# A decoder layer on one core: the bias of the output projection moves from a matmul into the weight

## What was changed

The bias matmul of the output projection is dropped. ScalarE writes a second copy of the turned rows, nT = turned on + 1, ahead of onT, and the projection multiplies nT with a changed weight. onT is still made, for the residual (the turn back into scaled_bank). In the drain, VectorE writes factors (b0 - g0)/D, TensorE sums them over the weight into on_bank, VectorE adds bo/D to this row and writes g0 * Wo + row over the weight. The row bo is loaded in the head of the second stage and not in the setup, and the setup splits one bias into parts where it split two.

```diff
@@ -41,8 +41,8 @@
 K_RUNS = [(0, HI, 1), (1, HI, 2)]
 STACK_DMAS = 2 * len(Q_RUNS)
 
-NB = 2
-B_V, B_O = range(NB)
+NB = 1
+B_V = 0
 PARTS_AT = (0, 32, 64)
 
 PAIRS = H // 2
@@ -180,7 +180,7 @@
 X_OFF = -1
 
 SPARE = 48
-FIRST_LOADS, RAW_LOADS, BUFFERS = 3, 9, 2
+FIRST_LOADS, RAW_LOADS, BUFFERS = 3, 8, 2
 WF_DONE = 2 + 6 + 2 + 3 + 3 + 3
 WEIGHTS_DONE = WF_DONE + 4
 SETUP_V = WEIGHTS_DONE + 6
@@ -269,13 +269,13 @@
         wq_raw, wk_raw, wv_raw = (late[:, 2 * i * D:2 * (i + 1) * D].rearrange("p (c n) -> p c n", c=DC)
                                   for i in range(3))
         idft_raw = o_sb[:]
-        full = heads[:].rearrange("p a s h d -> p a (s h d)")
+        full = heads[:].rearrange("p a s h d -> p a (s h d)")[:, 0:NB]
         wf_raw = made[:, 0:6 * D].rearrange("p (c i n) -> p c i n", c=DC, i=3)
         abw = made[:, 6 * D:9 * D].rearrange("p (i c n) -> p i c n", i=3, c=DC)
         shift = made[:, 9 * D:12 * D].rearrange("p (i n) -> p i n", i=3)
-        rest = made[:, 12 * D:14 * D].rearrange("p (i n) -> p i n", i=NB)
-        hi = made[:, 14 * D:15 * D].bitcast(BF16).rearrange("p (i n) -> p i n", i=NB)
-        mid = made[:, 15 * D:16 * D].bitcast(BF16).rearrange("p (i n) -> p i n", i=NB)
+        rest = made[:, 12 * D:13 * D].rearrange("p (i n) -> p i n", i=NB)
+        hi = made[:, 14 * D:15 * D].bitcast(BF16)[:, 0:D].rearrange("p (i n) -> p i n", i=NB)
+        mid = made[:, 15 * D:16 * D].bitcast(BF16)[:, 0:D].rearrange("p (i n) -> p i n", i=NB)
         row_sums = oT[:, 0, 0, 0:3 * DC].rearrange("p (i c) -> p i c", i=3)
         ab_left = oT[:, 0, 1, 0:3 * DC].rearrange("p (i c) -> p i c", i=3)
 
...
@@ -514,7 +515,6 @@
                     for dst, src in ((wk_raw, wk), (idft_raw, idft), (wq_raw, wq), (wv_raw, wv)):
                         load_weight(dst, src, raw_in)
                     sp.dma_start(w.cols[:], columns).then_inc(raw_in, 16)
-                    sp.dma_start(full[:, B_O], rows[1].partition_broadcast(P)).then_inc(raw_in, 16)
                     sp.dma_start(full[:, B_V], rows[0].partition_broadcast(P)).then_inc(raw_in, 16)
                     sp.dma_start(w.vec[:], rows[4:6].partition_broadcast(P)).then_inc(raw_in, 16)
                     sp.dma_start(w.picks[:], picks).then_inc(raw_in, 16)
@@ -716,13 +716,15 @@
                                              stop=(s == ST - 1), skip_group_check=True)
                     last.then_inc(pv_done[g], 1)
                 if half == 1 and st.i is None and st.t - off == B - 1:
+                    ffn.tensor(pe, head=True)
+
+            def step(st):
+                exp_scores(st, 7, 5)
+                if st.i is None and st.t == B + 4:
                     pe.wait_ge(o_set, B)
                     pe.wait_ge(v_done, B)
                     pe.wait_ge(mT_done, B)
-                    ffn.tensor(pe, head=True)
-
-            def step(st):
-                exp_scores(st, 7, 5)
+                    ffn.sums(pe)
                 max_scores(st, 3, 3)
                 piece(st, "spec_q")
                 piece(st, "turn_g")
@@ -1429,6 +1431,9 @@
     on, onT, gelu, o2, centred, h = old.kv_cross, old.kv, old.bound, old.unit_q, old.sums, old.g_cross
     diff, xr, xk, tanh, relu, gated = old.g_sb, old.h_sb, old.h2, old.x1, old.cT, old.x1b
     k2 = cut(old.qT, 0, DC, S)
+    nT = cut(old.q_rows[:, 2].rearrange("p s n -> p (s n)"), 0, DC, S)
+    factors = cut(old.g_odd[:].rearrange("p s n -> p (s n)"), 0, DC, P)
+    added = old.mag[:].rearrange("p s i n -> p (s i n)")[:, DC * D:(DC + 1) * D]
     small = old.kv_odd[:].rearrange("p s n -> p (s n)")
     stats = cut(small, 0, 3, ST, 6)
     moments = cut(small, 36, 3, ST, 2)
@@ -1439,19 +1444,21 @@
 
 
     wo_in, w_in, pad_set = old.aw_in[0], old.raw_in, old.buffers_set
-    WO_IN, W_IN, PAD_SET = 16 + 16, 16 * RAW_LOADS + 16 * 3, BUFFERS + 1
+    WO_IN, W_IN, PAD_SET = 16 + 2 * 16, 16 * RAW_LOADS + 16 * 3, BUFFERS + 1
     x1b_in, o_in, y_out = old.c_in, old.x_in, old.k_out
     turned = [old.pe_done[name] for name in ("turn_h", "spec_0", "spec_1", "spec_q", "turn_g", "inverse", "turn_h2",
                                              "proj_k", "proj_q", "cumsum")]
     stats_done, moments_done = old.stats_done + [old.h_done], old.moments_done + [old.h2_done]
     guard_set, var_done, rstd_done = old.guard_set + [old.mag_done], old.var_done + [old.log_done], old.rstd_done + [old.abs_done]
     neg_mean_done, shift_done = old.spec_done, old.sq_done
+    factors_set, sums_set, nT_done = turned[7:10]
     on_turned, wo_done, scaled_turned, h_turned, r_done, k_done, v_done = turned[:7]
     on_done, onT_done, gelu_done, o2_done, centred_done, x2_done = old.turned_parts
     h_done, hT_done, diff_done, xr_done = old.kv_products, old.kv_done, old.bound_done, old.unit_q_done
     xk_done, tanh_done, relu_done, k2_done = old.bound_hi, old.bound_lo, old.c_hi, old.c_lo
     gated_done, y_done = old.sums_done, old.g_products
 
+    WO_SET = B + 4 + DC
     FIRST, LOOP, STEPS, END = 0, 5, 24, B + 4
     HEAD_WEIGHTS = (((wo_sb, wo, wo_in),), ((wk, wk_t, w_in), (wr, wr_t, w_in)), ((wv, wv_t, w_in),))
     def sync(sp, head):
@@ -1479,6 +1486,8 @@
                 sp.dma_start(o[:, b], rows_of(o_dram, b)).then_inc(o_in[b], 16)
                 sp.wait_ge(old.x1_out[b], 16)
                 sp.dma_start(x1b[:, b], rows_of(x1_dram, b)).then_inc(x1b_in[b], 16)
+                if b == 0:
+                    sp.dma_start(added, w.inputs[5][1].partition_broadcast(P)).then_inc(wo_in, 16)
                 for to, source, done in HEAD_WEIGHTS[b]:
                     sp.dma_start(to, source.rearrange("(c p) n -> p c n", p=P)).then_inc(done, 16)
             return
@@ -1511,14 +1520,12 @@
             if st.live(1):
                 if st.past(1):
                     pe.wait_ge(gelu_done, st.after(1, 1))
-                pe.wait_ge(onT_done, st.after(1))
-                pe.matmul(wo_bank[:].rearrange("p (s n) -> p s n", s=ST), w.picks[:],
-                          w.bias[:, B_O].unsqueeze(1).to_broadcast([P, ST, D]), start=True, stop=False,
-                          skip_group_check=True)
-                pe.wait_ge(wo_in, WO_IN)
-                rows_times(wo_bank, onT, wo_sb, wo_done, first=False)
+                pe.wait_ge(factors_set, WO_SET)
+                pe.wait_ge(nT_done, st.after(1))
+                rows_times(wo_bank, nT, wo_sb, wo_done)
                 if st.past(1):
                     pe.wait_ge(o2_done, st.after(1, 1))
+                pe.wait_ge(onT_done, st.after(1))
                 for s in range(ST):
                     for c in range(DC):
                         last = pe.transpose(scaled_bank[:, s * D + c * P:s * D + (c + 1) * P],
@@ -1550,10 +1557,18 @@
                 rows_times(r_bank, xr, wr, r_done)
 
         if head:
+            pe.wait_ge(factors_set, B + 4)
             pe.wait_ge(on_done, B + 1)
             turn(on_bank, on, on_turned)
             return
         run_steps(pe, step, FIRST, LOOP, STEPS, END, base=B)
+
+    def sums(pe):
+        pe.wait_ge(factors_set, B + 3)
+        pe.wait_ge(wo_in, WO_IN)
+        for c in range(DC):
+            last = pe.matmul(on_bank[:, 0:D], factors[:, c], wo_sb[:, c], start=(c == 0), stop=(c == DC - 1))
+        last.then_inc(sums_set, 1)
 
     def scalar(act, head):
         def flat(a):
@@ -1602,6 +1617,12 @@
                 if st.past(0):
                     act.wait_ge(scaled_turned, st.after(0, 1))
                 act.wait_ge(on_turned, st.after(0))
+                if st.past(0):
+                    act.wait_ge(wo_done, st.after(0, 1))
+                else:
+                    act.wait_ge(old.o_added[0], B - 2)
+                    act.wait_ge(old.o_added[1], B - 2)
+                act.activation(nT[:].rearrange("p c n -> p (c n)"), on_bank[:], ACT.Identity, bias=w.one).then_inc(nT_done, 1)
                 for c in range(DC):
                     last = act.activation(onT[:, c], on_bank[:, c * S:(c + 1) * S], ACT.Identity,
                                           bias=w.b0[:, c:c + 1], scale=w.g0[:, c:c + 1])
@@ -1718,9 +1739,23 @@
 
         if head:
             v.memset(hT[:, :, 0:2], 0.0).then_inc(pad_set, 1)
+
+            left = small[:, 80:80 + DC]
+            v.tensor_tensor(left, w.b0, w.g0, ALU.subtract).then_inc(factors_set, 1)
+            v.wait_ge(factors_set, B + 1)
+            for c in range(DC):
+                v.tensor_scalar(factors[:, c], left[:, c:c + 1].to_broadcast([P, P]), 1.0 / D, None, ALU.mult) \
+                    .then_inc(factors_set, 1)
             v.wait_ge(o_in[0], Step(0, base=B).dma_after(0))
             row_stats(Step(0, base=B), 0, 0, o[:, 0])
             row_moments(Step(0, base=B), 0, 0, on_done)
+            v.wait_ge(wo_in, WO_IN)
+            v.wait_ge(sums_set, B + 1)
+            v.scalar_tensor_tensor(added, added, 1.0 / D, on_bank[:, 0:D], ALU.mult, ALU.add).then_inc(factors_set, 1)
+            v.wait_ge(factors_set, B + 4)
+            for c in range(DC):
```

(5 more changed lines are left out.)

## The computation

```python
x = x + attn(layernorm(x))                      # cumulative binding by FFT
Oh = Qh + softmax(Qh Kh^T / 4) Vh               # cross attention, 16 heads
O = layernorm(O) * g0 + b0                      # <- o, then on (plain layernorm), onT (with g0, b0)
O = O + gelu(O @ Wo + bo)                       # <- the output projection
x = x + layernorm(O) * g1 + b1
h = layernorm(x)                                # RWKV channel mix
h_prev = shift_by_one_row(h)
r = sigmoid((mu_r*h + (1-mu_r)*h_prev) @ W_r.T)
k = relu((mu_k*h + (1-mu_k)*h_prev) @ W_k.T) ** 2
x = x + r * (k @ W_v.T)
```

## Baseline

| | before |
|---|---|
| median of three runs | 1183.02 us (1181.09 to 1185.69) |
| the profiled execution's own time | 1181.41 us |
| its span | 1179.6 us |
| TensorE matmul busy | 1105.8 us (94%) |
| VectorE busy | 1013.4 us (86%) |
| ScalarE busy | 917.5 us (78%) |
| GpSimd busy | 569.8 us (48%) |
| the bias matmul of the second stage (line 1515), by its group | n_pair<-bias_rows,picks_sb, 128x512 bf16, one in each step |

### One profiled run, no edit

The page is one execution under the profiler, slowest core; times in us unless marked ns, Lnnn a source line. Parts: engine busy times, 40 slices in busy tenths (PEclk is TensorE's granted clock), DMA queues, the critical chain, the costliest instruction groups (busy, mean ns, idle before and its releaser), DMA issues. The chain is left out here.

```text
span 1179.6 us, 27998 instructions
## 1 busy us (share of the span) xinstructions
PE 1105.8 (94%) x8916; PEld 881.4 (75%) x8916; DVE 1013.4 (86%) x2335; ACT 917.5 (78%) x1483; POOL 569.8 (48%) x972
## 2 busy tenths in 40 slices
PE   6578999999999999999999999998776999999997
PEld 5467777777777787777777777776435888888886
DVE  6688999999999999999999999997425898989895
ACT  6565898888998888988889888887445676767673
POOL 1443455444554445554455545443113565656562
PEclk8798999999999999999999999999778999999999
DMA  4165575566655656655666556565431223232321
GB/s 133 45 152 135 134 179 135 138 166 149 168 148 129 154 155 159 168 131 142 158 155 179 131 135 163 140 149 151 95 111 54 82 80 107 80 107 80 107 72 46
DMA packets 135739, 150.44 MB, mean 128 GB/s; under 512 B 10112, under 2 KB 115072, under 8 KB 135680
## 3 DMA queue, kind: packets, MB, share of 16 engines
q1 hardware_dynamic: 135680, 149.70, 48.5%
HBM read 89.37 MB, written 60.29 MB: 127 GB/s over the span
## 5 line engine op out<-in xcount | busy, mean ns | idle before, releaser
L1095 DVE TENSOR_REDUCE neg_max<-n_pair 128x4 f32<-128x1024 f32 x256 | 311.3, 1216 | 43.2 <-PE n_pair L674 42.3
L791 ACT ACTIVATE probs<-t_pair 128x1024 f32<-128x1024 f32 x252 | 259.5, 1030 | 38.6 <-PE bank L714 20.8
L1371 POOL TENSOR_TENSOR o_sb<-q_rows,heads 128x256 f32<-128x256 f32 x64 | 46.7, 730 | 193.9 <-DVE heads L1110 193.9
L696 PE MATMUL t_pair<-q_stack,k_stack 51*128 51x256 f32 x1008 | 125.6, 328 | 14.4 <-ACT probs L791 8.8
L714 PE MATMUL bank<-probs,v_sb 128*32 128x256 f32 x2048 | 131.0, 398 | 0.5 <-ACT probs L791 0.5
L674 PE MATMUL n_pair<-k_stack,q_stack 48*128 48x256 f32 x1024 | 121.1, 314 | 10.6 <-DVE neg_max L1095 9.6
L696 PEld LDWEIGHTS t_pair<-q_stack,k_stack 51*128 51x128 f32 x1008 | 77.2, 189 | 55.4 <-issue 28.9
L604 PE MATMUL bank<-wf,hT 128*128 128x512 f32 x384 | 109.7, 424 | 8.8 <-DVE wf L1230 6.1
L674 PEld LDWEIGHTS n_pair<-k_stack,q_stack 48*128 48x128 f32 x1024 | 79.1, 188 | 44.1 <-issue 19.5
L1279 POOL TENSOR_TENSOR var_eps<-moments,eps_sb 128x2 f32<-128x2 f32 x64 | 17.7, 277 | 186.2 <-DVE moments L1028 186.2
L714 PEld LDWEIGHTS bank<-probs,v_sb 128*32 128x32 f32 x2048 | 59.3, 113 | 48.8 <-ACT probs L791 8.7
(11 more groups left out here) (176 smaller groups left out, 2904.2 us busy)
## 6 DMA issues: line engine op xcount, KB each, us to landing
k_scratch<-k_parts SPq DMA_DIRECT2D x32, 512.0 KB, 4.5
k_stack<-k_scratch SPq DMA_DIRECT2D x64, 256.0 KB, 4.7
q_scratch<-q_parts SPq DMA_DIRECT2D x32, 512.0 KB, 3.5
q_stack<-q_scratch SPq DMA_DIRECT2D x64, 256.0 KB, 4.3
x_sb<-in_x SPq DMA_DIRECT2D x32, 256.0 KB, 4.8
cT<-in_ctx SPq DMA_DIRECT2D x32, 256.0 KB, 4.9
k_stack<-k_scratch SPq DMA_DIRECT2D x64, 128.0 KB, 3.7
q_stack<-q_scratch SPq DMA_DIRECT2D x64, 128.0 KB, 4.9
```

Of the source, the lines that this page charges most:

```text
L696: last = pe.matmul(pair[:, 512 * c + s * S:512 * c + (s + 1) * S], k_stack[rows, r, j, s * P:(s + 1) * P], q_stack[rows, r, j], start=True ...
L791: act.activation(probs[:, 2 * (j % 4):2 * (j % 4) + 2].rearrange("p h s n -> p (h s n)"), pair[:], ACT.Exp, scale=SOFTMAX_SCALE).then_inc( ...
L1095: v.tensor_reduce(neg_max[:, st.slot(off), :, 2 * j:2 * j + 2].rearrange("p s c -> p c s"), n_pair[:].rearrange("p (c s n) -> p c s n", c= ...
L1371: pool.tensor_tensor(o_sb[:, :, cols], q_rows[:, r, :, cols], heads[:, half].rearrange("p s h d -> p s (h d)"), ALU.add) \
```

## Expected

The prediction took TensorE to set the pace in the last stage. From 1183.0 us it took 6.7 for the bias matmul and 0.5 for the first steps, added 0.2 for the drain: 1176.0 us, range 1172.5 to 1180.0.

## Measured

About level: a run takes 0.39% less time than it did.

| | before | after |
|---|---|---|
| median of 20 runs each | 1182.99 us (1177.0 to 1187.02) | 1178.14 us (1174.49 to 1180.88) |
| ratio | | 0.9961, 95% interval 0.9948 to 0.9975 |
| the profiled execution's own time | 1181.41 us | 1177.89 us |
| its span | 1179.6 us | 1176.0 us |
| TensorE matmuls | 8916 | 8888 |

The kernel became faster by 0.39%, that is 4.6 us of 1183 by the ratio (3.0 to 6.2 us by its interval). The forecast was 7.0 us. The time lies in the forecast range, but the gain stays under the 0.5% to which most of the chance had been given.

The account below looks back on a forecast made before the run.

Parts of the forecast that it names:

- The matmul is worth 0.21 us a step, 6.7 us in all: Last stage, TensorE: removing the bias matmul from each of 32 steps saves 0.21 us a step, 6.7 us.
- The new activation fits ScalarE's idle time: Each last-stage step: the added 0.60 us activation fills ScalarE's 0.60 us idle; the copy out of n_pair moves under 0.1 us.
- The slower outcome of 1195.5 us: Last-stage loop: the activation does not fit, each step lengthens by 0.39 us; slower by over 0.5% had chance 0.04.
- The first steps gain 0.5 us, as the product waits for the earlier activation only: First steps of the last stage: the output product needs only the new, earlier activation and waits 0.5 us less in all.
- The drain hides nearly all of its new work, 0.2 us lost: Drain: one short TensorE product and some 2.5 us of VectorE work are nearly all hidden, 0.2 us lost.
- The setup's lighter work counts as nothing: Setup: one load and half a bias split less, counted as nothing.
- The chances: Whole kernel: faster by over 0.5% 0.66, within 0.5% 0.30, slower by over 0.5% 0.04.

## Looking back

### Why the prediction was right in its main term and its gain too large in the sum

The main cause of the outcome is the bias matmul that is gone. It lay on TensorE's path in each step of the second stage, where TensorE is busy without a gap. With the matmul taken out and nothing else changed, the 26 steps from the sixth to the last output product took 213.83 us where they had taken 219.38, 0.213 us a step, and the kernel had 0.9938 of its time (0.9919 to 0.9957). The full change shows the same 213.83 us and had 0.9961 (0.9948 to 0.9975): 4.6 us less by the ratio, where 7.0 were forecast. Of the missing 2.4 us the traces show up to 1.0 in the drain. The cause of the rest stays open.

- *The matmul is worth 0.21 us a step, 6.7 us in all.* Right. It came from the gap in the chain of waits and not from the 0.38 us of busy time that the timeline gives for one such matmul, part of which lies over its neighbours. 32 x 0.213 is 6.8 us. The Trainium skill, "TensorE: Matmul & The Clock Gate", section "Wait — 56ns, not 53.3ns?", has 215.7 ns from start to start of matmuls of 512 columns at the full clock; the step's 0.213 us agree.
- *The new activation fits ScalarE's idle time.* Right in the loop: it took 0.67 us (0.60 had been assumed), the idle 0.60 us ahead of the copy of the turned rows vanished, and this copy began 0.12 us after the turn it needs, as before with 0.11. With this activation left out the 26 steps took 213.82 us, no less. The slower outcome of 1195.5 us, in which ScalarE would lengthen each step by 0.39 us, didn't come. Whether the activation costs something outside the loop is the open point below.
- *The first steps gain 0.5 us, as the product waits for the earlier activation only.* In the first step nothing but the matmul itself was gained: the product follows a wait of 0.99 us for VectorE before and after. In the second step it began 0.91 us after the turn's end in place of 1.64, as the bias matmul, which held the path for 0.38 us at the lower clock, is gone, and the wait is 0.35 us shorter (0.91 for 1.26). The term can't be checked by its sum. From the first to the sixth output product the time was 40.24 us before, 36.15 after, and 39.50 with the full change without the second copy; what differs most is whether the first two products ran near half clock (3.50 and 3.29 us before; 1.96 and 1.97 after).
- *The drain hides nearly all of its new work, 0.2 us lost.* This term was mis-sized in the trace that has the slow clock there. The forecast looked at VectorE's idle time and at the turn's wait for ScalarE. It did not ask what the product pushes back: it stands ahead of the last attention products, whose result ScalarE needs. At full clock the product took 1.13 us and 0.6 us of slack were left; at half clock it took 2.07 us and ScalarE waited 1.00 us. From the last but one score product to the first output product were 7.90 us without the product, 7.74 with it at full clock, 8.91 at half clock and 10.70 (887.45 to 898.15) with it done three times, where ScalarE waited 2.84 us. So 0 to 1.0 us are given back here, by the clock that the run happens to have. The times of the whole kernel don't show it: with all of the drain's work left out the kernel had 0.9954 (0.9938 to 0.9970), and with the product done three times 0.9957 (0.9941 to 0.9973).
- *The setup's lighter work counts as nothing.* No effect was seen: alone, it had 1.0008 (0.9993 to 1.0023), and with the setup put back the full change kept its 0.9961. Both intervals reach 1.8 us to either side, so this is shown no closer than that.

That leaves 6.8 us less up to 1.0, some 6 us, at the upper end of the measured 3.0 to 6.2. What takes the remaining 1 to 2 us is not settled. The two kernels without the second activation had 0.9938 both, one with the drain's work and one without; the four with it had 0.9954 to 0.9961, with the drain's product done not at all, once or three times. Of kernels run on the same chip, those with the activation took on average 2.6 us (0.2 to 4.9) and 2.2 us (0.2 to 4.3) more than those without. So the times point to the activation and not to the drain. But the traces show no cost of it in the second stage, neither in the steps nor in the tail (27.8 us in all). They differ in the first 870 us, where it doesn't run: 871.4 to 873.1 us in the four kernels with it, 866.7 to 870.1 in the four without. That can be chance of the clock, with one trace for each kernel, or an effect of the longer program that no run tested.

That the time fell inside the forecast range is in part luck of a wide range: the range held a gain of 3 to 10.5 us, and the forecast had no term for what is open here. The chances failed where the sum was trusted to 1 us: a forecast gain of 0.6% stood too near to the bound of 0.5% for 0.66 on its far side, when single runs of the kernel before spread over 10 us.

### What to carry to other kernels

Price an instruction on a busy engine by the gap that it makes in the chain of waits, and count how often that gap stands there; its busy time of 0.38 us was nearly double the 0.213 us that it cost here. When work is moved out of a loop into the turn between two stages, look at what stands behind it on its own engine, and not only at the engine's idle time: here the slack was enough at the full clock, with 0.6 us left, and not at the half, with 1.00 us of waiting. Before a difference of a few us between two traces is put down to a change, cut both traces at the same instructions, and compare the stretches that have the same code. And when the parts of a change are tested one by one, compare the whole times too: here the traces pointed to the drain and the times did not.

### What the runs showed of the hardware

The granted clock of TensorE falls to 0.50 (1.2 GHz) in spells, in the setup, in the drain and in the first steps of the second stage, where TensorE waits often: from 850 to 870 us it was 0.67 before and 0.50 after, with TensorE busy for 14.2 and 16.3 of the 20 us. It stays at 1.00 (2.4 GHz) in the loops nearly without gaps: from 300 to 500 us with 199.4 of 200 us busy, and from 940 to 1150 us with all 210 busy, in both kernels. The spells come at other times from trace to trace. In seven of the eight traces the same twelve products start at 21.1 to 21.7 us, behind the same wait of 6.1 us; they took 4.38 to 5.46 us. The first transfer of row maxima came at 101.7 to 106.8 us over eight traces. The Trainium skill, "TensorE: Matmul & The Clock Gate", section "Part 1: The HAM clock gate (the "warmup" mystery)", says that one kernel has different numbers of cold matmuls from run to run, by the phase of the gate at its start. The twelve products agree in that their times differ; that the phase is the reason, no run here shows.

A spell missed at one place can be met at another. In three kernels whose first two output products ran near half clock, the time up to the last transfer of row maxima had been short (866.71 to 867.96 us: before, the setup's part alone, and the full change without the second copy). In four kernels where both ran at full clock it had been longer (870.10 to 873.13 us). The eighth, the full change with the old setup, breaks the rule: 872.33 us and half clock for both (3.65 and 3.59 us). So single stretches can differ by more than the sum: the kernel with the matmul gone alone and the full change without the second copy have spans of 1172.1 and 1172.7 us, but differ by 2.8 us up to that transfer and by 3.1 us the other way in the first steps.

An activation from a PSUM bank with a bias tile (128x512, Identity) took 0.67 us where the second stage's copies and functions of the same shape from PSUM without one took 0.58 to 0.60; no run changed the bias alone.
